# The last layer's end reordered on four engines: a gate product in halves, late gates in other PSUM banks

## The chip, the cores and the metric

One Trainium2 chip, all 8 of its cores. Each core computes its own 4 of 32 sequences and no core talks to another. The metric is the device time in microseconds of the slowest core, from one launch.

## The reference

The input x is 32 sequences of 64 tokens with 256 features. Four sublayers follow each other, each adding to the residual:

```python
x = x + xattn0(layernorm(x), ctx)      # 16 heads of 128, 4 kv heads, rope, context and causal keys
x = x + ffn0(layernorm(x))             # the sum of 8 factor matrices, and a bias
x = x + xattn1(layernorm(x), ctx, seg) # 16 heads, compressed queries and keys, a mask by segment ids
x = x + ffn1(layernorm(x))             # below
```

The change is in the last one (with a few lines ahead of it):

```python
residual = hidden_states
x = _rmsnorm(hidden_states, ln1_w)
attn = _attention(x, Wq, Wk, Wv, Wo)        # 16 heads of 16, causal
mod = MOD_SCALE * jnp.tanh(attn @ A)        # rank 16
h = _rmsnorm(residual, ln2_w)
gate_pre = h @ W_in_base.T + mod * (h @ A) @ B
gate = jax.nn.silu(gate_pre)
up = h @ W_up_base.T
mlp_out = gate * up @ W_down.T              # 1024 hidden features
return residual + mlp_out
```

(hidden_states is the normalized input, so the kernel adds both xres and xn as the residual.)

## The kernel before

A core has 256 tokens, as two token tiles t = 0, 1 of 128 tokens (two sequences each). There is no planner: five engine programs are written out by hand as lists of calls, and semaphores join them. An engine runs its list strictly in order, so a call that waits holds up everything written behind it on its engine. SP issues the loads and stores, POOL (GpSimd) does powers, sums and the low parts of weights, ACT copies out of PSUM and does exponentials and tanh, DVE does the reductions, and PE all products.

Work units of softmax are numbered: 0 to 7 are the first attention, 8 to 11 the second (scores2(0) to scores2(3)), 12 to 15 the small attention of the last layer (scores3(0) to scores3(3); token tile w // 2, half of the heads w % 2). A unit v of the last layer goes: scores3 on PE into the bank s_ps; max1(v) on DVE (L977 a maximum, L980 the subtraction into sq, which frees s_ps and counts arg_done); exp1(v) on ACT (L597); invert1(v) on DVE (L986, L987, L989: sum, reciprocal, product); transpose_probs(v) on PE into t_ps (L1342); probs_out(v) on ACT (L603); attend3(v - 12) on PE into o_ps (L1578). Both units of a token tile accumulate into o_ps, and what comes out is attn @ A. tanh(t) on ACT (L712) and modulation(t) on DVE (L1073 to L1078, four small operations on 16 partitions) make modT, the left operand of the modulation product.

The feed-forward part has four blocks m = 0 to 3: token tile m // 2, half of the 1024 hidden features m % 2. A block goes: up(m), 6 matmuls of 128x512 into up_banks[m] (L113 to L115: low times high, high times low, high times high parts, for 2 chunks c of the 256 features); gate(m), 6 more into gate_banks[m]; modulate(m), one matmul more that closes the same accumulation (L1620); gate_tanh(m) on ACT (L736); gated(m) on DVE (L1095, L1096), which makes act_f; transpose_act(m) on PE (L1630) into act_banks[m]; act_high(m) on ACT (L742) and act_low(m) on DVE (L1102), the high and low parts; down(m) on PE, 12 matmuls of 128x256; add_mlp(t) on DVE and the store on SP close a tile. wb_high on ACT (L722) and wb_low on DVE (L1084) make the two parts of the matrix B that modulate needs.

On POOL, rstd_of(layer, t) (L345) makes the reciprocal deviation that norm_x on DVE (L908) waits for; clear_b (L402) zeroes the tile wb, and its end lets SP load wb and then the down weights; norm_weights (L408, L409) scale the query and key weights of the last layer. clear_b and norm_weights wait for the load of mod_w (L312). x_high (L528) is ACT's copy of the transposed xn.

Each of the eight PSUM banks has a list of users. Of the banks here, before: q_ps[0] and q_ps[1] hold the up products 0 and 1, the gates 0 and 1, the transposed activations 0 and 1 and then the gates 2 and 3; qT_ps and n_ps hold the up products 2 and 3; t_ps and s_ps the transposed activations 2 and 3. So gate(2) waits for act_low(0) and gate(3) for act_low(1).

Of the kernel before, what the change touches and what calls it, by code (L numbers as in the profile page):

```python
# [23 lines left out]
CK = D // P  # L24
# [23 lines left out]
U0, U1, U2, U3 = 0, 8, 12, 16  # L48
# [69 lines left out]
def program(nc, dram):  # L118
    with ExitStack() as ctx:
# [130 lines left out]

        v_banks = [s_ps, o_ps, t_ps, out_ps]

        up_banks, gate_banks = [q_ps[0], q_ps[1], qT_ps[:], n_ps[:]], [q_ps[0], q_ps[1], q_ps[0], q_ps[1]]
        act_banks, down_banks = [q_ps[0], q_ps[1], t_ps[:], s_ps[:]], [out_ps, o_ps]

        def n_half(t):

# [70 lines left out]
        def _(pool):  # L328
# [12 lines left out]
            def rstd_of(layer, t):  # L341
                if layer == 0:
                    pool.wait_ge(s["halves_done"], 1)
                pool.wait_ge(of("var_done", t), layer + 1)
                pool.tensor_tensor(rstd[:, t:t + 1], var[:, t:t + 1], minus_half[:, 0:1], ALU.pow).then_inc(of("rstd_done", t), 1)  # L345
# [24 lines left out]
            def normalize(v, blocks):  # L370
                pool.wait_ge(s["inv_done"], v + 1)
                p = prob[:, v % 2].rearrange("p (b k) -> p b k", b=blocks)
                pool.tensor_tensor(p, p, along(s_inv[:, v % 2, 0:blocks], 2, 512 // blocks), ALU.mult).then_inc(s["pn_done"], 1)  # L373
# [25 lines left out]
            def clear_b():  # L399

                pool.wait_ge(s["mod_in"], 16)
                pool.memset(wb[:], 0.0).then_inc(s["wmul_done"], 1)  # L402
# [64 lines left out]
            rstd_of(1, 0)  # L467
            add_bias(0)
            normalize(7, 4)
            rstd_of(2, 0)  # L470
            clear_b()
            norm_weights(0)
            norm_weights(1)
            rope_add2(0)
# [30 lines left out]
        def _(act):  # L505
# [88 lines left out]
            def exp1(v):  # L594
                act.wait_ge(s["arg_done"], v + 1)
                act.wait_ge(s["t_ready"], v - 1)
                act.activation(prob[:, v % 2], sc, ACT.Exp, scale=SCALE1 if v < U2 else SCALE2).then_inc(s["exp_done"], 1)  # L597

            def probs_out(v):
                act.wait_ge(s["t_ready"], v + 1)  # L600
                if v >= 2:
                    act.wait_ge(s["pv_ready"], v - 1)
                act.activation(probT[:, v % 2], t_ps[:], ACT.Copy).then_inc(s["pt_done"], 1)  # L603
# [104 lines left out]
            def tanh(t):  # L708
                act.wait_ge(s["pv_ready"], U2 + 2 * t + 2)
                for q in range(SPT):  # L710
                    toks = slice(q * SEQ, (q + 1) * SEQ)
                    last = act.activation(th[:, t, toks], o_ps[32 * q:32 * q + RA, t * P + q * SEQ:t * P + (q + 1) * SEQ], ACT.Tanh)  # L712
                last.then_inc(of("tanh_done", t), 1)
# [6 lines left out]
            def wb_high():  # L720
                act.wait_ge(s["wb_in"], 48)
                act.activation(wb3[:], wb[:], ACT.Copy).then_inc(s["wbhi_done"], 1)  # L722

            def up_out(m):
                act.wait_ge(s["up_ready"], m + 1)

                act.wait_ge(s["q2_ready"], 8)
                act.activation(up_sb[:, m], up_banks[m], ACT.Copy).then_inc(s["upc_done"], 1)
# [9 lines left out]
            def act_high(m):  # L738
                act.wait_ge(s["atr_ready"], m + 1)
                if m >= 2:  # L740
                    act.wait_ge(s["down_ready"], m - 1)
                act.activation(act_hi[:, m % MH].rearrange("p f n -> p (f n)"), act_banks[m], ACT.Copy).then_inc(s["ahi_done"], 1)  # L742
# [113 lines left out]
            down_high(1)  # L856
            probs_out(12)
            exp1(13)
            up_out(0)
            probs_out(13)  # L860
            down_high(2)
# [2 lines left out]
            down_high(3)  # L864
            queries3(1)
            ha_out(1)
            wb_high()
            u_out(1)
            tanh(0)
            exp1(14)  # L870
# [2 lines left out]
            gate_tanh(0)  # L873
            gate_tanh(1)
            probs_out(15)
            act_high(0)
            tanh(1)
            act_high(1)
            gate_tanh(2)
            gate_tanh(3)  # L880
# [4 lines left out]
        def _(dve):  # L885
# [169 lines left out]
            def rms_rows(t):  # L1055
                dve.wait_ge(of("rrms_done", t), 1)
                dve.wait_ge(of("xn_done", t), 4)
                dve.wait_ge(s["job_ready"], 2)
                dve.tensor_scalar(yh[:, t], xn[:, t], rrms[:, t:t + 1], None, ALU.mult).then_inc(of("yh_done", t), 1)
# [21 lines left out]
            def wb_low():  # L1081

                dve.wait_ge(s["wbhi_done"], 1)
                dve.tensor_tensor(wb3[64:64 + RA], wb[64:64 + RA], wb3[64:64 + RA].bitcast(F32), ALU.subtract).then_inc(s["wb3_done"], 1)  # L1084
# [141 lines left out]
            mean_square(1)  # L1226
            norm_x(3, 1)
            rms_rows(1)
            x_low(3, 1)
            keys3(1)  # L1230
            wb_low()
            modulation(0)
            max1(14)
            invert1(14)
            max1(15)
            invert1(15)
            gated(0)
            gated(1)
            act_low(0)
            modulation(1)  # L1240
            act_low(1)
            gated(2)
            gated(3)
# [6 lines left out]
        def _(pe):  # L1250
# [329 lines left out]
                                         start=half == 0 and k == 0, stop=half == 1 and k == PAIRS - 1, skip_group_check=True)  # L1580
                last.then_inc(s["pv_ready"], 1)

            def normed_columns(out, k, m, stop):

                t, cols = m // MH, slice(m % MH * FH, (m % MH + 1) * FH)
                pe.wait_ge(s["wglo_done"], 4 if k else 8)
                pe.wait_ge(of("xlo_done", t), 2)
                for c in range(CK):
                    last = matmul3(pe, out, (xT_hi[:, c, t], xT_lo[:, c, t]), (wg_hi[:, CK * k + c, cols], wg_lo[:, CK * k + c, cols]),
                                   c == 0, stop and c == CK - 1)  # L1590
                return last
# [10 lines left out]
                        pe.wait_ge(of("ha_done", t), 1)  # L1602
                normed_columns(up_banks[m], 1, m, True).then_inc(s["up_ready"], 1)

            def gate(m):

                if m == 0:
                    pe.wait_ge(s["upc_done"], 1)
                elif m == 1:
                    pe.wait_ge(s["qe_done1"], 1)  # L1610
                    pe.wait_ge(s["k_done1"], 1)
                else:
                    pe.wait_ge(s["alo_done"], m - 1)
                normed_columns(gate_banks[m], 0, m, False)

            def modulate(m):
                t, h = m // MH, m % MH
# [4 lines left out]

            def transpose_act(m):
                pe.wait_ge(s["act_done"], m + 1)
                if m == 2:
                    pe.wait_ge(s["pt_done"], U3)
                if m == 3:
                    pe.wait_ge(s["arg_done"], U3)
                for k in range(FH // P):
                    last = pe.transpose(act_banks[m][:, k * P:(k + 1) * P], act_f[:, m % MH, k * P:(k + 1) * P], ident[:])  # L1630
                last.then_inc(s["atr_ready"], 1)
# [145 lines left out]
            attend3(1)  # L1777
            scores3(2)
            up(2)
            gate(1)  # L1780
            scores3(3)
            transpose_probs(14)
            modulate(0)
            modulate(1)
            up(3)
            attend3(2)
            transpose_probs(15)
            transpose_act(0)
            attend3(3)
            transpose_act(1)  # L1790
            gate(2)
            modulate(2)
            gate(3)
            modulate(3)
            down(0)
            transpose_act(2)
# [86 lines left out]
```

## Time and profile before

| what | us |
|---|---|
| median of 3 runs | 176.26 (174.14 to 176.37) |
| the profiled execution | 174.31 |
| its span on the slowest core, core 4 | 172.3 |
| spans of the 8 cores | 170.9 to 172.3 |
| PE busy in that span | 153.4 (89%) |
| DVE busy | 103.3 (60%) |
| ACT busy | 97.8 (57%) |
| POOL busy | 80.5 (47%) |

The span runs from the first to the last instruction of a core; what the profiled execution has above it lies outside the instructions. The granted clock of TensorE is full in all 40 slices of the span. The last layer's end, which the change reorders, is the stretch from about 134 us on. All rows below are of core 4, in microseconds from the start of its span.

### The profile page before, as it was taken

The numbers are of one execution on the slowest core, as the hardware profiler recorded it, in microseconds if no ns is written. First come the engines' busy times: TensorE is split into PE (matmuls) and PEld (weight loads), VectorE is DVE, ScalarE is ACT, GpSimd is POOL, SyncE is SP. The second block draws the span as 40 slices with busy tenths as digits, with TensorE's granted clock in tenths as the row PEclk, the third lists the DMA queues.
The fourth block names the chain that finished last, engine by engine and source line by source line (L and its number), as shares of the span: only waits on it lengthen the run. The fifth ranks groups of instructions, "written<-read, shape, count | busy, mean of one in ns | idle before, by whom it ended". The sixth has DMA issues, their size and how long they took to land. (4 is left out here: it accounts for less than half of the span.)

```text
span 172.3 us, 3215 instructions; the slowest of 8 cores (170.9 to 172.3 us)
## 1 busy us (share of the span) xinstructions
PE 153.4 (89%) x1072; PEld 113.7 (66%) x1072; DVE 103.3 (60%) x232; ACT 97.8 (57%) x309; POOL 80.5 (47%) x88
## 2 busy tenths in 40 slices
PE   0395999897999999999989988998999989986993
PEld 0232454474887877999778775777777776764893
DVE  0633348897877676334506878359766742779660
ACT  2133567988689487666327566655764377335320
POOL 1226244675687958876547749239120362000000
PEclk9999999999999999999999999999999999999999
DMA  5999999039981212299744000000000000000010
GB/s 147 238 305 321 338 333 204 5 114 321 270 330 67 67 61 61 67 214 304 268 116 175 4 2 0 0 6 0 4 0 0 0 4 0 4 0 0 0 34 30
DMA packets 5615, 19.02 MB, mean 110 GB/s; under 512 B 1040, under 2 KB 1744, under 8 KB 4832
## 3 DMA queue, kind: packets, MB, share of 16 engines
q1 hardware_dynamic: 5456, 18.76, 35.9%
q8 instruction: 9, 0.15, 0.3%
q10 hardware_dynamic: 144, 0.07, 0.1%
q14 instruction: 6, 0.05, 0.1%
HBM read 18.56 MB, written 0.26 MB: 109 GB/s over the span
## 5 line engine op out<-in xcount | busy, mean ns | idle before, releaser
L352 POOL TENSOR_TENSOR rs<-ms,minus_half 128x4 f32<-128x4 f32 x12 | 13.4, 1119 | 12.2 <-DVE ms L931 12.0
L554 ACT ACTIVATE sq<-q_ps 128x128 f32<-128x128 f32 x48 | 12.6, 280 | 6.7 <-PE q_ps L1270 3.5
L603 ACT ACTIVATE probT<-t_ps 128x512 f32<-128x512 f32 x16 | 9.5, 596 | 10.4 <-PE t_ps L1342 10.3
L1368 PE MATMUL out_ps<-wo,att 128*128 128x256 f32 x64 | 15.2, 381 | 0.0
L360 POOL TENSOR_TENSOR qr<-qc,qs 128x512 f32<-128x512 f32 x10 | 12.7, 1268 | 4.1 <-DVE qs L955 4.1
L1368 PEld LDWEIGHTS out_ps<-wo,att 128*128 128x128 f32 x64 | 11.5, 190 | 1.6 <-issue 0.4
L590 ACT ACTIVATE prob<-s_ps,s_bias 128x128 f32<-128x128 f32 x32 | 11.3, 374 | 1.4 <-DVE s_bias L963 1.3
L944 DVE TENSOR_TENSOR qn<-q_ps,rs 128x512 f32<-128x512 f32 x12 | 8.2, 687 | 5.7 <-POOL rs L352 4.7
L364 POOL TENSOR_TENSOR wd_lo<-wd_raw,wd_hi 128x512 fp32r<-128x512 f32 x4 | 5.1, 1264 | 12.6 <-ACT wd_hi L510 12.6
L345 POOL TENSOR_TENSOR rstd<-var,minus_half 128x1 f32<-128x1 f32 x8 | 4.6, 570 | 13.3 <-DVE var L904 13.3
L1342 PE MATMUL t_ps<-ident,prob 128*128 128x128 f32 x64 | 9.9, 276 | 1.0 <-DVE prob L989 1.0
L416 POOL TENSOR_TENSOR wg_lo<-wg_raw,wg_hi 128x512 fp32r<-128x512 f32 x8 | 10.7, 1353 | 0.0
L554 ACT ACTIVATION_READ_ACCUMULATOR sq<-q_ps 128x1 f32 x48 | 10.2, 212 | 0.0
L397 POOL TENSOR_TENSOR qf<-qc,qs 128x256 f32<-128x256 f32 x8 | 6.0, 755 | 8.7 <-DVE qs L1047 8.6
L953 DVE TENSOR_TENSOR qc<-qn,cos_w 128x512 f32<-128x512 f32 x10 | 9.3, 929 | 1.3 <-POOL qr L360 0.9
L373 POOL TENSOR_TENSOR prob<-prob,s_inv 128x512 f32<-128x512 f32 x8 | 8.7, 1089 | 2.9 <-DVE s_inv L971 2.8
L1270 PE MATMUL q_ps<-wq,xT_f 128*128 128x512 f32 x20 | 9.5, 598 | 0.2 <-DVE qn L944 0.2
L380 POOL TENSOR_TENSOR fsum<-fsum,fac 128x512 f32<-128x512 f32 x7 | 8.9, 1269 | 1.5 <-DMA fac<-in_factors 1.5
L597 ACT ACTIVATE prob<-sq 128x512 f32<-128x512 f32 x8 | 5.1, 632 | 7.8 <-DVE sq L980 7.8
L1342 PEld LDWEIGHTS t_ps<-ident,prob 128*128 128x128 f32 x64 | 7.5, 140 | 2.6 <-DVE prob L989 1.3
L1329 PEld LDWEIGHTS s_ps<-keysT,qT 128*128 128x128 f32 x64 | 8.1, 191 | 0.7 <-issue 0.5
L1329 PE MATMUL s_ps<-keysT,qT 128*128 128x128 f32 x64 | 8.5, 276 | 0.0
(231 smaller groups left out, 418.2 us busy)
## 6 DMA issues: line engine op xcount, KB each, us to landing
mla_v<-in_mla_v SPq DMA_DIRECT2D x1, 2560.0 KB, 16.1
wq<-in_wq SPq DMA_DIRECT2D x4, 512.0 KB, 14.1
wo<-in_wo SPq DMA_DIRECT2D x4, 512.0 KB, 17.7
fac<-in_factors SPq DMA_DIRECT2D x7, 256.0 KB, 2.7
mla_q<-in_mla_q SPq DMA_DIRECT2D x1, 1280.0 KB, 7.7
mod_w<-in_mod_w SPq DMA_DIRECT2D x1, 1024.0 KB, 7.6
wg_raw<-in_w_upT SPq DMA_DIRECT2D x1, 1024.0 KB, 11.7
wg_raw<-in_w_inT SPq DMA_DIRECT2D x1, 1024.0 KB, 13.7
```

The source lines that it names most:

```text
L352: pool.tensor_tensor(rs[:, j % 2], ms[:, j % 2], minus_half[:, 0:G], ALU.pow).then_inc(s["rs_done"], 1)
L360: pool.tensor_tensor(qr[:, n % 2], qc[:], qs[:], ALU.add).then_inc(s["radd_done"], 1)
L380: pool.tensor_tensor(fsum[:], fsum[:], fac[:, r % 2], ALU.add).then_inc(s["fadd_done"], 1)
L416: pool.tensor_tensor(wg_lo[:, row, cols], wg_raw[:, row, cols], wg_hi[:, row, cols].bitcast(F32), ALU.subtract).then_inc(s["wglo_done"], 1)
L554: last = act.activation(sq[:, g], q_ps[j % 2][:, g * HD:(g + 1) * HD], ACT.Square, accum_out=ss[:, j % 2, g:g + 1])
L590: last = act.activation(prob[:, b, k * P:(k + 1) * P], s_ps[:, k * P:(k + 1) * P], ACT.Exp, bias=s_bias[:, b, k:k + 1], accum_out=s_sum[:, ...
L603: act.activation(probT[:, v % 2], t_ps[:], ACT.Copy).then_inc(s["pt_done"], 1)
L953: dve.tensor_tensor(qc[:], qn[:, j % 2], along(cos_w[:, k], 1, G), ALU.mult)
L1270: last = pe.matmul(q_ps[j % 2], xT_f[:, c, t], wks[:, c] if kind == "s" else wq[:, g, c], start=c == 0, stop=c == CK - 1)
L1329: pe.matmul(s_ps[:, k * P:(k + 1) * P], qT[:, b, q, 2 * h:2 * h + 2].rearrange("p h t -> p (h t)"), keysT[:, SPT * t + q, g], start=k == 0 ...
L1342: last = pe.transpose(t_ps[:, k * P:(k + 1) * P], prob[:, v % 2, k * P:(k + 1) * P], ident[:])
L1368: last = pe.matmul(out_ps[:, t * D:(t + 1) * D], att0[:, u % 2, h], wo[:, g * HPG + h], start=g == 0 and h == 0, stop=g == G - 1 and h == ...
```

## The change

- PSUM: gates 2 and 3 go to s_ps and t_ps instead of q_ps[0] and q_ps[1]; the transposed activations 2 and 3 go to qT_ps and n_ps instead of t_ps and s_ps. The waits follow: gate(2) waits for the last max1, gate(3) for the last probs_out, and transpose_act(2) and (3) for nothing but their activations.
- PE: scores3(3) goes ahead of gate(1), up(3) ahead of modulate(0) and (1). gate(2) is cut in two: its first 3 matmuls go ahead of attend3(3), the other 3 behind it. attend3(3) goes ahead of transpose_act(0). gate(3) goes ahead of modulate(2).
- ACT: wb_high goes ahead of up_out(0); tanh(1) goes ahead of act_high(0).
- DVE: wb_low goes ahead of x_low(3, 1); modulation(0) behind max1(15); modulation(1) ahead of act_low(0).
- POOL: clear_b goes ahead of rstd_of(2, 0).

No instruction is added or taken away.

```diff
-        up_banks, gate_banks = [q_ps[0], q_ps[1], qT_ps[:], n_ps[:]], [q_ps[0], q_ps[1], q_ps[0], q_ps[1]]
-        act_banks, down_banks = [q_ps[0], q_ps[1], t_ps[:], s_ps[:]], [out_ps, o_ps]
+        up_banks, gate_banks = [q_ps[0], q_ps[1], qT_ps[:], n_ps[:]], [q_ps[0], q_ps[1], s_ps[:], t_ps[:]]
+        act_banks, down_banks = [q_ps[0], q_ps[1], qT_ps[:], n_ps[:]], [out_ps, o_ps]
@@ POOL @@
             normalize(7, 4)
+            clear_b()
             rstd_of(2, 0)
-            clear_b()
             norm_weights(0)
@@ ACT @@
             exp1(13)
+            wb_high()
             up_out(0)
...
             ha_out(1)
-            wb_high()
             u_out(1)
...
             probs_out(15)
+            tanh(1)
             act_high(0)
-            tanh(1)
             act_high(1)
@@ DVE @@
             rms_rows(1)
+            wb_low()
             x_low(3, 1)
             keys3(1)
-            wb_low()
-            modulation(0)
             max1(14)
             invert1(14)
             max1(15)
+            modulation(0)
             invert1(15)
             gated(0)
             gated(1)
+            modulation(1)
             act_low(0)
-            modulation(1)
             act_low(1)
@@ PE @@
-            def normed_columns(out, k, m, stop):
+            def normed_columns(out, k, m, stop, part=None):
...
-                for c in range(CK):
+                for c in range(CK) if part is None else (part,):
...
-            def gate(m):
+            def gate(m, part=None):
...
+                elif m == 2:
+                    pe.wait_ge(s["arg_done"], U3)
                 else:
-                    pe.wait_ge(s["alo_done"], m - 1)
-                normed_columns(gate_banks[m], 0, m, False)
+                    pe.wait_ge(s["pt_done"], U3)
+                normed_columns(gate_banks[m], 0, m, False, part)
...
             def transpose_act(m):
                 pe.wait_ge(s["act_done"], m + 1)
-                if m == 2:
-                    pe.wait_ge(s["pt_done"], U3)
-                if m == 3:
-                    pe.wait_ge(s["arg_done"], U3)
...
             scores3(2)
             up(2)
+            scores3(3)
             gate(1)
-            scores3(3)
             transpose_probs(14)
+            up(3)
             modulate(0)
             modulate(1)
-            up(3)
             attend3(2)
             transpose_probs(15)
+            gate(2, 0)
+            attend3(3)
+            gate(2, 1)
             transpose_act(0)
-            attend3(3)
             transpose_act(1)
-            gate(2)
+            gate(3)
             modulate(2)
-            gate(3)
             modulate(3)
             down(0)
             transpose_act(2)
```

## Rows read from the trace of the kernel before

**Rows 1.** Busy time of each engine in one stretch, with granted clock and DMA

```profile
core 4: us, PE busy (x) PEld busy (x) DVE busy (x) ACT busy (x) POOL busy (x), PEclk, DMA share, GB/s
156.00:159.00 3.00, 2.22 (x28) 1.49 (x26) 2.88 (x5) 1.59 (x4) 0.00 (x0) 1.00 0.00 0
```

**Rows 2.** Timeline of PE: start, duration, operation, count; idle before and its releaser

```profile
145.17 0.38 PE L1555 MATMUL s_ps<-causal,mask_rows 128*128 128x512 bf16 x1
145.48 1.43 PE L1564 MATMUL s_ps<-kd,qm 64*64 64x64 f32 x32
146.84 0.50 PE L113 MATMUL qT_ps<-wg_hi,xT_lo 128*128 128x512 f32 x1
...
149.85 0.38 PE L1555 MATMUL s_ps<-causal,mask_rows 128*128 128x512 bf16 x1
...
155.78 0.66 PE L1342 MATMUL t_ps<-ident,prob 128*128 128x128 f32 x4 [0.43 <-DVE prob L989]
157.11 0.66 PE L1630 MATMUL q_ps<-ident,act_f 128*128 128x128 f32 x4 [0.67 <-DVE act_f L1096]
157.69 0.63 PE L1578 MATMUL o_ps<-probT,u_pairs 128*16 128x64 f32 x16
...
159.17 0.50 PE L113 MATMUL q_ps<-wg_hi,xT_lo 128*128 128x512 f32 x1
...
160.67 0.39 PE L1620 MATMUL q_ps<-wb,modT 128*128 128x512 f32 x1
...
162.62 0.28 PE L113 MATMUL out_ps<-wd_hi,act_lo 128*128 128x256 f32 x1
...
164.05 0.60 PE L1630 MATMUL t_ps<-ident,act_f 128*128 128x128 f32 x4
...
165.91 0.60 PE L1630 MATMUL s_ps<-ident,act_f 128*128 128x128 f32 x4
...
167.92 0.38 PE L113 MATMUL o_ps<-wd_hi,act_lo 128*128 128x256 f32 x1
```

**Rows 3.** Timeline of DVE in the same stretch

```profile
141.45 0.61 DVE L916 SCALAR_TENSOR_TENSOR xT_lo<-n_ps,late,xT_hi 128x128 fp32r<-128x128 f32 x2 [2.20 <-ACT xT_hi L535]
...
145.71 1.22 DVE L1084 TENSOR_TENSOR wb<-wb,wb 16x1024 fp32r<-16x1024 f32 x1 [0.64 <-ACT wb L722]
147.18 0.28 DVE L1073 TENSOR_TENSOR mod<-th,ha 16x128 f32<-16x128 f32 x1 [0.25 <-ACT th L712]
...
148.29 0.69 DVE L977 TENSOR_REDUCE s_max<-s_ps 128x8 f32<-128x512 f32 x1
...
151.36 0.69 DVE L989 TENSOR_TENSOR prob<-prob,s_inv 128x512 f32<-128x512 f32 x1
...
161.73 0.69 DVE L1095 SCALAR_TENSOR_TENSOR silu<-silu,q_ps 128x512 f32<-128x512 f32 x1 [0.90 <-ACT silu L736]
```

**Rows 4.** Timeline of ACT in the same stretch

```profile
137.05 0.60 ACT L728 ACTIVATE up_sb<-q_ps 128x512 f32<-128x512 f32 x1 [2.71 <-PE q_ps L115]
...
144.64 1.04 ACT L722 ACTIVATE wb<-wb 128x1024 fp32r<-128x1024 f32 x1
...
156.48 0.60 ACT L603 ACTIVATE probT<-t_ps 128x512 f32<-128x512 f32 x1 [0.83 <-PE t_ps L1342]
```

**Rows 5.** Timeline around clear_b, all durations of L908, and the load of mod_w

```profile
84.44 0.56 POOL L345 TENSOR_TENSOR rstd<-var,minus_half 128x1 f32<-128x1 f32 x1 [1.92 <-DVE var L904]
84.95 0.95 POOL L402 MEMSET wb<- 128x1024 f32 x1
...
85.04 1.01 DVE L908 TENSOR_SCALAR xn<-xres,mv,rstd 128x256 f32<-128x256 f32 x1 [0.68 <-POOL rstd L345]
...
86.25 0.60 ACT L610 ACTIVATE att<-o_ps 128x512 f32<-128x512 f32 x1 [2.00 <-PE o_ps L1354]
...
L908 DVE TENSOR_SCALAR xn<-xres,mv,rstd x8: 402/414/1008, 6.3 to 137.9; 128x256 f32<-128x256 f32 x8
...
L312 SPq DMA_DIRECT2D mod_w<-in_mod_w x1: 432/432/432, 72.4 to 72.4; - x1
DMA to landing us min/median/max: 7.6/7.6/7.6
```

## Prediction

> **What bounds the kernel now.** I read the page first: PE has the largest busy share, but an average over a program of many short stages says little about its end. So I went to the end in the timelines, engine by engine, and held them against the chain of waits, which runs through the edited stretch without a break. In the last feed-forward stretch PE is not full: between 156 and 159 us it is busy for 2.22 of 3.00 us, while DVE is busy for 2.88 [rows 1]. The gaps of PE end when DVE hands over probabilities or activations, or ACT the copied ones. From 159.17 on PE is dense: third gate product 159.17, its modulation 160.67, the fourth gate product, down(0) at 162.62, the third transposition 164.05, down(1), the fourth transposition 165.91, down(2), and down(3) at 167.92 [rows 2]. The last is released by act_low(3), not by PE. So the end is set twice: by a PE queue that starts its dense part late, and by a fixed tail of 2.01 us from the fourth transposition to down(3). A gain must show as an earlier fourth transposition.
>
> **The change on the path, step by step.** Times are those of the profiled execution on its slowest core, whose span is 172.3 us and which took 174.31 us; new times are my working.
>
> Step 1, DVE takes max1(14) before modulation(0). Scores3(2) end at 145.48 + 1.43 = 146.91 [rows 2], but the maximum starts at 148.29, right behind a modulation that began at 147.18 [rows 3]. Now it starts at 146.96: 1.33 us earlier. The chain maximum, subtraction, exponential, inversion took from 148.29 to 151.36 + 0.69 = 152.05, 3.76 us, so the normalized probabilities are there at 150.72, and the subtraction, which frees s_ps, is done at 148.38.
>
> Step 2, scores3(3) goes before gate(1). It started at 149.85, behind up(2) and gate(1), which fill PE from 146.84, 1.50 us each [rows 2]. Now PE is free after up(2) at 148.34 and the bank at 148.38, so scores3(3) starts at 148.42 and ends 1.74 us later (145.17 to 146.91 for the second unit), at 150.16. DVE is then still at the inversion of unit 14. Max1(15) follows that inversion directly, before and now, so it is 1.33 us earlier too: from 150.64, with two operations of 0.69 us and the hand-over 1.41, to 152.05. The exponential starts at 152.08.
>
> Step 3, what modulation(0) costs at its new place. It lies behind max1(15): 151.97 to 153.05 (1.08 us). Queued behind it on DVE is invert1(15), which could have started at 152.74 and now starts at 153.05; who waits for that is transpose_probs(15). It was 155.78 [rows 2] and becomes 155.78 - 1.33 + 0.30 = 154.75: 1.03 us earlier. PE reaches modulate(0) at 150.09 + 1.50 (gate(1)) + 0.43 (transposition: 164.05 to 165.91 less down(0)'s 1.43) + 1.50 (up(3)) = 153.52, 0.47 us after the modulation is done. So that wait is hidden, and beyond 0.47 us of lateness it costs one for one. Two modulates and attend3(2) then fill PE to about 154.7.
>
> Step 4, attend3(3) goes before transpose_act(0), and half of the third gate product goes into the hole before it. Probs_out(15) started 0.70 us behind its transposition, at 156.48, and takes 0.60 [rows 4]; now it runs from 155.45 to 156.05. Attend3(3) started at 157.69, behind transpose_act(0) at 157.11; now it starts at 156.10, 1.59 us earlier. The half product (0.75 us and up to 0.10 for the change of kind, below) fills 155.18 to 155.98, so it delays nothing. It may do so because it goes into s_ps, free since max1(15); its old bank waited for act_low(0), which is why the old one started at 159.17.
>
> Step 5, PE from there: attend3 0.63, second half 0.80, two transpositions 0.80, gate(3) 1.50, so modulate(2) issues at 156.10 + 3.73 = 159.83 instead of 160.67: 0.84 earlier. Its cover: gated(0) and gated(1) start on DVE at 154.62 and take 2.72, to 157.34; PE asks for the second at 157.93. Tanh(1) needs attend3(3) and ACT is free, so modulation(1) runs from 157.3 to 158.4, 1.4 us ahead of need. act_low(0) comes 2.0 us behind transpose_act(0) (before: 157.11 to 159.17 [rows 2]), at 159.55, and down(0) wants it at 160.30. That modulation(1) stands ahead of act_low(0) costs nothing as act_high(0) is not done before 158.8; if it slips more than 0.75 us, down(0) waits.
>
> Step 6, the third activation. From modulate(2)'s issue to gated(2)'s start took 1.06 (160.67 to 161.73), and gated(2), two DVE operations of 0.69, takes 1.41 [rows 2, 3]. So act_f is ready at 159.83 + 2.47 = 162.30. PE issues modulate(3) and down(0) from 160.06 and has done them by about 161.75; it waits 0.6 us and starts the third transposition at 162.35 instead of 164.05: 1.70 us earlier. The gain doubles here, since in the old order gate(3) stood between modulate(2) and this transposition, and in the new one it stands ahead of both.
>
> Step 7, the tail as before: down(1) and the fourth transposition 1.86 later, at 164.21; gated(3) is done at 163.7. Act_low(3) and down(3) 2.01 later, at 166.22, instead of 167.92. Everything behind is the same work. **Sum of what is gained:** 1.33 by the maximum, less 0.30 for the modulation behind it, is 1.03 at the fourth softmax's transposition; plus 0.56 for the attention that no longer stands behind transpose_act(0) is 1.59; less 0.75 on the way from attend3(3) to modulate(2), which takes 3.73 instead of 160.67 - 157.69 = 2.98 with the other half and a transposition more in it, is 0.84; plus 0.86 from modulate(2) to the third transposition, 2.52 instead of 3.38, is 1.70 us. The execution would take 174.31 - 1.70 = 172.6 us.
>
> **Edits costed at nothing.** wb_high (1.04 us on ACT at 144.64) goes ahead of up_out(0), before which ACT idles 2.71 us [rows 4]; wb is long loaded. u_out(1) and tanh(0) come 1.0 and 0.9 us earlier, needed by modulation(0) only, which now has 5 us. wb_low (1.22 us) goes ahead of x_low(3,1), before which DVE idles 2.20 us [rows 3]. Without that cover each costs its length at most: 1.04 and 1.22.
>
> clear_b (0.95 us) goes ahead of rstd_of(2,0) on POOL. There POOL idles 1.92 us, from 82.52, and it waits for mod_w, issued at 72.4 and landed 7.6 us later, at 80.0 [rows 5]; so it runs from 82.5 to 83.5, and rstd at 84.44 stays. Queued past it are norm_weights (which start 0.95 us earlier) and, on SP, the wb and w_down loads, released 2.4 us earlier; the only loads in flight beside them are the gate weights', whose first reader is gate_weights(0) on ACT, behind queries2 in program order. There is a side effect. The xn that this rstd releases, at 85.04, took 1.01 us where the median of eight is 0.41, and lay beside the memset, which ended at 84.95 + 0.95 = 85.90; xn ended at 86.05 [rows 5]. What stands beside it now is norm_weights: a small wa_s and then wqk_s, which I count as long as the memset. If xn gets its turn first, it ends near 85.5 and gives nothing, because x_high(2,0) stands behind attention0_out(6) on ACT, at 86.25 with 0.60; if it has to sit out wqk_s too, it ends near 86.3, transposition and copy follow, and the chain loses about 0.15. I take 0; bounds a loss of 0.15 and 0. The Trainium skill (SBUF — State Buffer, Who interferes with whom) has the rule that a DVE operation of this kind and a GpSimd one exclude each other, for a whole instruction; by that rule either order may come, and the 1.01 us of the trace agrees with it.
>
> Not shown by itself is what PE pays for the two more changes between kinds of matmul that the halves bring: nothing at least, and at most 0.43 us each, a whole transposition with both of its changes. One lies in a hole and one on the path; I take 0.05 to 0.1 (four transpositions pass in 0.43 with two changes among them), and keep 0.43 for the range. Gates into s_ps and t_ps instead of q_ps: the same matmul in other banks, 0.
>
> **Rivals.**
> A. Smaller gain: one of the close meetings slips, as DVE is almost without a gap from 149 to 158. modT(0) has 0.47 us to spare, gated(1) 0.6, act_low(0) 0.75, the half product 0.1. If modulation(0) is kept waiting or attend3(3) starts 0.5 to 1 later, modulate(2) moves as much: gain 0.6 to 1.2, 173.1 to 173.7. For it: DVE's 2.88 of 3.00 [rows 1].
> B. No change: the tail's own chain of ACT and DVE decides whatever PE does. It would need gated(2) to be no earlier; against it, its start follows modulate(2) within 1.06 us both times. 174.3.
> C. Slower: clear_b waits for mod_w. Rstd(2,0) starts at 84.44, so mod_w must land by 84.44 - 0.95 = 83.5 at the latest; it lands 3.5 us before [rows 5]. Beyond that, rstd, xn and all behind wait one for one. It decides against the change from a landing 3.5 + 1.7 = 5.2 us later, 85.2 us; say at 87, 176.1 by the profiled execution. It would have to take over 12.5 us instead of 7.6; for it speaks only that the loads of the same stretch share the engines.
> D. Larger gain: the switches cost nothing and PE's 0.6 us wait of step 6 shrinks: 2.1 us, 172.2.
>
> **How the numbers follow.** The median of the runs shown is 176.26 (174.14 to 176.37), 1.95 above the profiled execution. Taking 1.70 from it gives 174.5, which I forecast as the median; executions like the profiled one would be at 172.6. Chances: forecast (1.3 to 2.0 us gained) 0.60, A 0.20, B 0.08, C 0.05, D 0.07. The range must hold both levels of the runs: from 174.14 less 2.1, 172.0, to 176.4, where a median of 176.26 meets no gain; this leaves out most of C and little else. The likeliest case alone is 172.1 to 175.1. Two per cent, about what a measurement of this kernel can tell from no change, is 3.5 us: no case but noise reaches it on the fast side (0.04), C and noise on the slow side (0.04), within 0.92.
>
> **What would show it.** Counted on the slowest core and shifted by its own start of scores3(2) (145.17): the maximum 1.8 us behind that start (before 3.1); transpose_probs(15) 9.6 (10.6); attend3(3) 10.9 (12.5); modulate(2) 14.7 (15.5); third transposition 17.2 (18.9) with about 0.6 us of PE idle before it, ended by act_f; down(3) 21.0 (22.7). Everything up to scores3(2) unchanged within 0.2 us, xn(2,0) shorter than 1.01. Wrong if PE waits for modT before modulate(0), or for act_low before down(0), or if rstd's release is mod_w.

## The result, and the profile after

The changed kernel takes 173.08 us (median of 20 runs), the kernel before in the same series 175.45. The ratio is 0.9893, with a 95% interval from 0.986 to 0.9927: faster by about 1.9 us, or 1.1%. (The ratio leaves out disturbed runs of both, such as one near 194 us in each series.)

Spans and clocks of the changed kernel's profiled execution, per core:

```profile
core 3: 172.2 us, clock 0.990
core 4: 170.3 us, clock 1.000
```

The slowest core is one whose TensorE clock was lower for a while (0.50 between 18 and 20 us, long ahead of the edited stretch). All comparisons below are therefore between cores whose clock is full in the last stretch, and are counted from the start of scores3(2) on that core: 145.17 before [rows 2], 144.93 on core 4 after. In that count down(3) starts at the same time on all cores of one kernel, within 0.02 us in these two profiles and within 0.05 us in the later ones, so differences of 0.1 us can be read.

The timeline of PE, core 4, after:

```profile
144.93 0.38 PE L1555 MATMUL s_ps<-causal,mask_rows 128*128 128x512 bf16 x1
...
154.52 0.66 PE L1342 MATMUL t_ps<-ident,prob 128*128 128x128 f32 x4
154.93 0.48 PE L113 MATMUL s_ps<-wg_hi,xT_lo 128*128 128x512 f32 x1
...
155.87 0.63 PE L1578 MATMUL o_ps<-probT,u_pairs 128*16 128x64 f32 x16
156.42 0.50 PE L113 MATMUL s_ps<-wg_hi,xT_lo 128*128 128x512 f32 x1
...
158.02 0.48 PE L113 MATMUL t_ps<-wg_hi,xT_lo 128*128 128x512 f32 x1
...
159.50 0.40 PE L1622 MATMUL s_ps<-wb,modT 128*128 128x512 f32 x1
...
159.96 0.28 PE L113 MATMUL out_ps<-wd_hi,act_lo 128*128 128x256 f32 x1
...
162.02 0.66 PE L1628 MATMUL qT_ps<-ident,act_f 128*128 128x128 f32 x4 [0.47 <-DVE act_f L1096]
...
163.94 0.60 PE L1628 MATMUL n_ps<-ident,act_f 128*128 128x128 f32 x4
...
165.96 0.39 PE L113 MATMUL o_ps<-wd_hi,act_lo 128*128 128x256 f32 x1
```

| us behind the start of scores3(2) | before | forecast | after |
|---|---|---|---|
| maximum of unit 14 | 3.12 | 1.8 | 1.79 |
| transpose_probs(15) | 10.61 | 9.6 | 9.59 |
| attend3(3) | 12.52 | 10.9 | 10.94 |
| modulate(2) | 15.50 | 14.7 | 14.57 |
| third transposition | 18.88 | 17.2 | 17.09 |
| fourth transposition | 20.74 | 19.0 | 19.01 |
| down(3) | 22.75 | 21.0 | 21.03 |

What to see in the rows: the half product at 154.93 lies between transpose_probs(15) and attend3(3), the other half (156.42) behind it, and gate(3) at 158.02 stands ahead of modulate(2) at 159.50. The third transposition waits for act_f: down(0) is issued from 159.96, and 1.43 us later PE has nothing to issue until 162.02. (That is a wait of 0.63 us by the issue times; the 0.47 in the brackets counts from the end of the last matmul.) The tail from the fourth transposition (163.94) to down(3) (165.96) is 2.02 us (before 2.01).

The DVE side, core 4, after:

```profile
139.08 1.22 DVE L1084 TENSOR_TENSOR wb<-wb,wb 16x1024 fp32r<-16x1024 f32 x1
141.21 0.61 DVE L916 SCALAR_TENSOR_TENSOR xT_lo<-n_ps,late,xT_hi 128x128 fp32r<-128x128 f32 x2 [0.92 <-ACT xT_hi L535]
...
146.72 0.69 DVE L977 TENSOR_REDUCE s_max<-s_ps 128x8 f32<-128x512 f32 x1 [1.89 <-PE s_ps L1564]
...
151.72 0.27 DVE L1073 TENSOR_TENSOR mod<-th,ha 16x128 f32<-16x128 f32 x1
```

The maximum (146.72) no longer has the modulation in front of it; that starts at 151.72, behind max1(15). wb_low (139.08) fills the gap before x_low(3,1), which still starts when ACT releases it.

Busy time in the stretch that answers to [rows 1], shifted by the start of scores3(2):

```profile
core 4: us, PE busy (x) PEld busy (x) DVE busy (x) ACT busy (x) POOL busy (x), PEclk, DMA share, GB/s
155.76:158.76 3.00, 3.00 (x31) 2.52 (x31) 2.49 (x8) 1.38 (x5) 0.00 (x0) 1.00 0.00 0
```

PE is now full where it was busy for 2.22 of 3.00 us, and DVE has some room again (2.49 instead of 2.88).

Around clear_b, all engines, core 4, after:

```profile
82.13 0.95 POOL L402 MEMSET wb<- 128x1024 f32 x1
...
84.11 0.56 POOL L345 TENSOR_TENSOR rstd<-var,minus_half 128x1 f32<-128x1 f32 x1 [1.03 <-DVE var L904]
...
84.64 0.22 POOL L408 TENSOR_TENSOR wa_s<-late 128x16 f32<-128x16 f32 x1
...
84.71 1.30 DVE L908 TENSOR_SCALAR xn<-xres,mv,rstd 128x256 f32<-128x256 f32 x1 [0.68 <-POOL rstd L345]
84.82 1.04 POOL L409 TENSOR_TENSOR wqk_s<-mod_w,late 128x512 f32<-128x512 f32 x1
...
86.97 0.68 PE L1445 MATMUL n_ps<-xT_f,late 128*96 128x128 f32 x4 [0.47 <-ACT xT_f L528]
```

The memset now runs at 82.13, long before rstd. But xn takes 1.30 us, not 1.01 or less: it ends at 86.01, 0.15 us behind the wqk_s at 84.82. In [rows 5] it ended 0.15 us behind the memset. From the start of rstd(2,0), compress(0) starts 2.86 us later instead of 2.74, on each of the eight cores of either profile, within 0.01 us. From compress(0) to scores3(2) both kernels take 57.95 to 58.00 us, so these 0.12 us are the only loss ahead of the last stretch.

### The profile page after: what moved, and what is told of

Same layout as the page of the kernel before. It is cut to its first block and busy times, and to the rows that moved or that the text cites. A ratio compares the mean times of both kernels' runs of the same rounds, so it can differ in the third digit from the quotient of the medians.

```text
span 172.2 us, 3214 instructions; the slowest of 8 cores (169.2 to 172.2 us)
## 1 busy us (share of the span) xinstructions
PE 153.5 (89%) x1072; PEld 113.9 (66%) x1072; DVE 103.3 (60%) x232; ACT 97.8 (57%) x309; POOL 80.9 (47%) x88
## 5 line engine op out<-in xcount | busy, mean ns | idle before, releaser
L931 DVE TENSOR_SCALAR ms<-ss 128x4 f32<-128x4 f32 x12 | 3.5, 292 | 8.6 <-ACT sq L554 8.5
```

## Experiments

Down(3) in each run, on cores at full clock in this stretch, in us behind the start of scores3(2): before 22.75, changed 21.03. x5, x8 and x9 were executed once each, so only their traces speak.

**x1: the new ACT and DVE lists alone**, in the kernel before.

```diff
 kernel before: PE list, banks and POOL list unchanged
-ACT and DVE lists of the kernel before
+ACT and DVE lists of the changed kernel
```

> The old PE order, the old banks and the old POOL order, with the new ACT and DVE lists alone. My theory (the moves only pay together, as each list is cut to the other): modulation(0) now lies behind max1(15), and in the old PE order modulate(0) stands ahead of up(3), attend3(2) and transpose_probs(15), so PE waits for it. max1(14) is 1.3 us earlier, but scores3(3) still stands behind gate(1), so max1(15) starts near 151.6 instead of 152.0, modulation(0) ends near 154.0, and modulate(0) issues there instead of at 152.5. attend3(3) about 0.3 us later than before, act_low(0) behind modulation(1) and so 1.8 us later; gate(2) waits for it. Sum: 1.5 to 2 us slower than before, about 1.01. Rival (DVE's order is what was gained, by the 1.33 us of the maximum; PE's list only follows): about 1 us faster than before, 0.994.

PE on core 2, whose clock stayed full:

```profile
150.55 0.66 PE L1342 MATMUL t_ps<-ident,prob 128*128 128x128 f32 x4
153.21 0.71 PE L1620 MATMUL q_ps<-wb,modT 128*128 128x512 f32 x2 [2.00 <-DVE modT L1078]
...
160.14 0.50 PE L113 MATMUL q_ps<-wg_hi,xT_lo 128*128 128x512 f32 x1 [1.78 <-DVE act_lo L1102]
```

PE waits 2.00 us for the modulation that stands behind max1(15) while its own order wants it first, and 1.78 us for act_low(0). Down(3) at 24.51, that is 1.76 us later than before, within the 1.5 to 2 I had. The maximum was at 1.78, as early as in the changed kernel, and bought nothing. But the time went up by more than those 1.8 us: the ratio is 1.0248 (1.0172 to 1.0323), 4.3 us. The rest goes with the clock. Busy times and granted clock (PEclk, third figure from the end) of core 5, two microseconds a row:

```profile
core 5: us, PE busy (x) PEld busy (x) DVE busy (x) ACT busy (x) POOL busy (x), PEclk, DMA share, GB/s
...
149.00:151.00 2.00, 1.93 (x37) 1.51 (x36) 1.14 (x3) 0.00 (x0) 0.00 (x0) 1.00 0.00 0
151.00:153.00 2.00, 0.10 (x1) 0.00 (x0) 1.85 (x7) 0.96 (x2) 0.00 (x0) 0.76 0.00 0
153.00:155.00 2.00, 1.89 (x5) 1.55 (x6) 1.93 (x4) 1.36 (x3) 0.00 (x0) 0.50 0.00 0
155.00:157.00 2.00, 2.00 (x11) 1.16 (x11) 1.93 (x4) 0.00 (x1) 0.00 (x0) 0.50 0.00 0
```

From 151 to 153 us PE did 0.10 us of work, waiting for the modulation, and the granted clock went to 0.50, that is 1.2 instead of 2.4 GHz, from 153 to 157 us. It fell again in the second wait. There down(3) came at 28.45, on core 0 with one fall at 26.03, on core 2 without any at 24.51. Seven of eight cores had such a fall in this stretch, none in the profile before. So the new order costs 1.76 us, and what the slowest core loses beyond that goes with the falls. The link between wait and fall is read from these rows, and no run here varied the wait alone.

**x2: the new PE order and banks alone**, with the old ACT, DVE and POOL lists.

```diff
 changed kernel: PE list and banks unchanged
-ACT, DVE and POOL lists of the changed kernel
+ACT, DVE and POOL lists of the kernel before
```

> The new PE order and banks with the old ACT, DVE and POOL lists. My theory: max1(14) is late again (3.1 us behind the start of scores3(2)), so PE idles 1.4 us ahead of scores3(3) and 0.4 are won at attend3(3); but tanh(1) stands behind act_high(0) and modulation(1) behind act_low(0), so modulate(2) waits for modT until about 1.2 us later than before and act_low(1) is in the way of gated(2); the third transposition is about 0.3 us later than before. Sum: 0.2 to 0.5 us slower than before, 1.002. Rival (banks and gate halves are what was gained, as gates 2 and 3 no longer wait for act's parts): 0.8 to 1.7 us faster, 0.992.

PE on core 6, at full clock:

```profile
149.54 0.38 PE L1555 MATMUL s_ps<-causal,mask_rows 128*128 128x512 bf16 x1 [1.36 <-DVE sq L980]
...
156.99 0.63 PE L1578 MATMUL o_ps<-probT,u_pairs 128*16 128x64 f32 x16
...
161.43 0.47 PE L1622 MATMUL s_ps<-wb,modT 128*128 128x512 f32 x1 [0.64 <-DVE modT L1078]
...
164.03 0.66 PE L1628 MATMUL qT_ps<-ident,act_f 128*128 128x128 f32 x4 [0.47 <-DVE act_f L1096]
```

Down(3) at 23.11, 0.36 us later than before; ratio 1.0092 (1.0047 to 1.0136). Attend3(3) does come 0.4 us earlier (12.14), and then modulate(2) waits for modT, which tanh(1) and modulation(1) make behind act's parts. So the banks and the halves won nothing without the other lists. Here, too, the time shows more than the trace at full clock. On core 4 the same wait ahead of scores3(3), 1.35 us there, was followed by a fall of the clock (the columns as above):

```profile
148.00:150.00 2.00, 0.75 (x15) 0.55 (x17) 1.27 (x3) 0.63 (x1) 0.00 (x0) 1.00 0.00 0
150.00:152.00 2.00, 1.93 (x27) 1.58 (x24) 1.93 (x4) 0.00 (x0) 0.00 (x0) 0.81 0.03 8
152.00:154.00 2.00, 2.00 (x7) 1.50 (x7) 1.27 (x3) 0.63 (x1) 0.00 (x0) 0.50 0.00 0
```

and down(3) came at 24.72 there.

**x3: modulation(0) ahead of max1(14) again**, in the changed kernel.

```diff
+            modulation(0)
             max1(14)
             invert1(14)
             max1(15)
-            modulation(0)
             invert1(15)
```

> The changed kernel with one move undone: modulation(0) on DVE ahead of max1(14) again. My theory: modulation(0) takes 1.1 us at 145.9 to 147.1 on core 4 and now starts 0.9 us earlier than in the kernel before, because wb_high is out of ACT's way. So the maximum starts near 147.1 instead of 146.7: only 0.35 us later, and invert1(15) no longer has the modulation in front of it (0.3 us back). Net at attend3(3) and at the end: 0 to 0.1 us slower than the changed kernel, ratio to before 0.989 to 0.990. That would mean that moving wb_high and wb_low made most of the 1.33 us, and not the order of the two on DVE. Rival (the order of maximum and modulation makes the 1.33 us, as the prediction's step 1 has it): 1.0 us slower than the changed kernel, 0.995.

DVE on core 4, with scores3(2) starting at 144.03:

```profile
145.12 0.28 DVE L1073 TENSOR_TENSOR mod<-th,ha 16x128 f32<-16x128 f32 x1 [1.19 <-ACT th L712]
...
146.22 0.69 DVE L977 TENSOR_REDUCE s_max<-s_ps 128x8 f32<-128x512 f32 x1
```

Down(3) at 21.32: 0.29 us slower than the changed kernel, neither my 0 to 0.1 nor the rival's 1.0. (The ratio, 0.9944 from 0.9903 to 0.9985, can't tell these apart.) The maximum starts at 2.19, only 0.40 us later, since tanh(0) is ready 0.92 us earlier without wb_high in front of it. I had counted on 0.30 us coming back, as invert1(15) no longer stands behind the modulation. PE on the same core shows why only 0.11 do:

```profile
152.80 0.63 PE L1622 MATMUL q_ps<-wb,modT 128*128 128x512 f32 x2
153.36 0.63 PE L1578 MATMUL o_ps<-probT,u_pairs 128*16 128x64 f32 x16
153.91 0.66 PE L1342 MATMUL t_ps<-ident,prob 128*128 128x128 f32 x4
```

Scores3(3) and all behind it on PE are 0.41 us late, modulate(0) and attend3(2) follow without a gap, and transpose_probs(15) is now held by PE's own queue, at 9.88, not by its probabilities.

**x9: both moves of the wb parts undone**, in the changed kernel.

```diff
@@ ACT @@
-            wb_high()
             up_out(0)
...
             ha_out(1)
+            wb_high()
             u_out(1)
@@ DVE @@
-            wb_low()
             x_low(3, 1)
             keys3(1)
+            wb_low()
```

> The changed kernel with both moves of the wb parts undone: wb_high behind ha_out(1) on ACT, wb_low behind keys3(1) on DVE; modulation(0) stays behind max1(15). x3 put modulation(0) first and lost only 0.29 us, as the wb moves had made its start 0.92 us earlier. My theory: either of the two edits does most of it, so undoing the wb moves alone costs nothing either: wb_low then runs from 0.5 to 1.8 us behind the start of scores3(2), just ahead of the maximum at 1.79, u_out(1) ends just ahead of up(2); the maximum at 1.78 to 1.85 and down(3) at 21.03 to 21.1. Rival (the wb moves carry the most of the 1.33 us by themselves): the maximum at 2.5 or later, down(3) at 21.5 or later.

DVE on core 6, with scores3(2) starting at 144.58:

```profile
145.12 1.22 DVE L1084 TENSOR_TENSOR wb<-wb,wb 16x1024 fp32r<-16x1024 f32 x1 [0.65 <-ACT wb L722]
146.37 0.69 DVE L977 TENSOR_REDUCE s_max<-s_ps 128x8 f32<-128x512 f32 x1
```

The maximum at 1.79, down(3) at 21.03: nothing is lost, as forecast. wb_low just fits ahead of the maximum. Together with x3: either edit alone brings the maximum to 2.19 or to 1.79 from 3.12; with modulation(0) moved, the wb moves are worth nothing.

**x4: tile 1's pair back**, in the changed kernel.

```diff
@@ ACT @@
-            tanh(1)
             act_high(0)
+            tanh(1)
@@ DVE @@
-            modulation(1)
             act_low(0)
+            modulation(1)
```

> The changed kernel with tile 1's pair back: act_high(0) ahead of tanh(1) on ACT, act_low(0) ahead of modulation(1) on DVE. My theory: tanh(1) then waits for act_high(0), modulation(1) runs 2.1 us later, modT is ready about 0.75 us after PE wants modulate(2), and that comes out whole at the third transposition (17.8 us behind the start of scores3(2) instead of 17.1) and at the end: ratio to before 0.993 to 0.994. Rival (PE's 0.6 to 0.7 us wait ahead of the third transposition absorbs it): within 0.1 us of the changed kernel, 0.989.

PE on core 0, with scores3(2) starting at 143.91:

```profile
159.29 0.47 PE L1622 MATMUL s_ps<-wb,modT 128*128 128x512 f32 x1 [0.66 <-DVE modT L1078]
...
161.90 0.66 PE L1628 MATMUL qT_ps<-ident,act_f 128*128 128x128 f32 x4 [0.48 <-DVE act_f L1096]
```

modulate(2) at 15.38, behind a wait of 0.66 us for modT; third transposition at 17.99, still with 0.48 us of waiting for act_f; down(3) at 21.92. So 0.89 us slower than the changed kernel, 0.1 to 0.2 more than I had; ratio to before 0.9917 (0.9876 to 0.9959). PE's wait ahead of the third transposition absorbs nothing of it: it hangs on modulate(2) itself.

**x5 and x6: gate(2) in one piece**, behind or ahead of attend3(3), in the changed kernel.

```diff
@@ x5 @@
             transpose_probs(15)
-            gate(2, 0)
             attend3(3)
-            gate(2, 1)
+            gate(2)
             transpose_act(0)
@@ x6 @@
             transpose_probs(15)
-            gate(2, 0)
+            gate(2)
             attend3(3)
-            gate(2, 1)
             transpose_act(0)
```

> The changed kernel with gate(2) in one piece behind attend3(3). My theory: the hole ahead of attend3(3) stays empty, and the three matmuls that filled it stand on PE's way to modulate(2): attend3(3) still 10.94 us behind the start of scores3(2), modulate(2) 0.7 us later (15.2 to 15.3 instead of 14.57), the third transposition at 17.8, down(3) at 21.7. Rival (PE waits 0.6 us ahead of the third transposition anyway, so the half saves nothing): third transposition at 17.1.

PE in x5, core 3, with scores3(2) starting at 144.63:

```profile
155.57 0.63 PE L1578 MATMUL o_ps<-probT,u_pairs 128*16 128x64 f32 x16 [0.69 <-ACT probT L603]
...
159.90 0.40 PE L1622 MATMUL s_ps<-wb,modT 128*128 128x512 f32 x1
```

The hole ahead of attend3(3) is back (0.69 us), modulate(2) at 15.27, third transposition at 17.80, down(3) at 21.72. As forecast: having half of the product in the hole saves 0.69 us against having the whole one behind attend3(3).

> The changed kernel with gate(2) in one piece ahead of attend3(3). My theory: attend3(3) comes 0.55 us later (11.5 instead of 10.94 behind the start of scores3(2)), but PE has no hole and one change between kinds of matmul less, so modulate(2) issues at 14.3 instead of 14.57; modulation(1) is done at about 13.7, still ahead of it. Down(3) at 20.8 instead of 21.03: 0.25 us faster than the changed kernel, and the cut in halves would then be worth nothing against the whole product at the same place. Rival (attend3(3) sets the end, so half a product is all that fits ahead of it): 0.55 us slower, down(3) at 21.6.

In x6 attend3(3) came at 11.57, modulate(2) at 14.46 and down(3) at 20.93: 0.10 us faster than the changed kernel where I had 0.25, and not 0.55 slower. The ratio to before is 0.989 (0.9815 to 0.9965), which can't resolve that. What counts is that the hole is filled, not by how much, and by the trace the cut in halves buys nothing over the whole product at the same place. A late attention costs nothing as long as modulation(1) is ready before modulate(2).

**x8: clear_b behind rstd_of(2,0) again**, in the changed kernel.

```diff
-            clear_b()
             rstd_of(2, 0)
+            clear_b()
             norm_weights(0)
```

> The changed kernel with clear_b behind rstd_of(2,0) again. My theory (the GpSimd operation that runs beside xn decides how long xn sits, and here wqk_s, which starts 0.71 us behind rstd's start, lasts longer than the memset): xn back from 1.30 to 1.01 us, compress(0) back from 2.86 to 2.74 us behind the start of rstd(2,0), everything behind 0.1 us earlier. Rival (the new place is neutral or a gain, the 1.30 is chance): xn 1.30 or 0.41, compress at 2.86 or earlier than 2.74.

All engines, core 3:

```profile
83.88 0.56 POOL L345 TENSOR_TENSOR rstd<-var,minus_half 128x1 f32<-128x1 f32 x1 [1.92 <-DVE var L904]
84.39 0.95 POOL L402 MEMSET wb<- 128x1024 f32 x1
...
84.48 1.01 DVE L908 TENSOR_SCALAR xn<-xres,mv,rstd 128x256 f32<-128x256 f32 x1 [0.67 <-POOL rstd L345]
...
86.62 0.68 PE L1445 MATMUL n_ps<-xT_f,late 128*96 128x128 f32 x4 [0.64 <-ACT xT_f L528]
```

xn is back at 1.01 us, compress(0) at 2.74 behind rstd's start. The move of clear_b costs 0.12 us, and its new place is the cause: x7, x11 and x12, which have clear_b back too, show the 1.01 us on all eight cores, and x10, which has not, 1.29 to 1.30.

**x7 and x11: modulate(2) ahead of gate(3)**, with clear_b back (that edit, the one of x8, is left out of the diff); x10 is the changed kernel beside x11 on the same chip. On PE this undoes one move of the change, as the kernel before also had modulate(2) ahead of gate(3).

```diff
             transpose_act(1)
-            gate(3)
             modulate(2)
+            gate(3)
             modulate(3)
```

> The changed kernel with modulate(2) ahead of gate(3) on PE, and clear_b behind rstd_of(2,0) again. My theory: modulate(2) then waits only for modT, at 13.15 behind the start of scores3(2), instead of issuing at 14.57 behind gate(3). DVE takes act_low(0) and act_low(1) meanwhile and starts gated(2) at about 15.0 instead of 15.63; the third transposition at 16.5 instead of 17.09, down(3) at 20.45 instead of 21.03: 0.6 us. clear_b gives back 0.1. Ratio to before 0.985. Rival (DVE's act_low keeps gated(2) where it is, or PE's wait for modT pushes gate(3) and down(0) back as much): 0 to 0.1 us.

PE in x7, and the DVE operation that finishes act_f for the third transposition, core 4, with scores3(2) starting at 144.55:

```profile
157.87 0.47 PE L1622 MATMUL s_ps<-wb,modT 128*128 128x512 f32 x1
...
160.04 0.69 DVE L1096 SCALAR_TENSOR_TENSOR act_f<-silu,qT_ps 128x512 f32<-128x512 f32 x1
...
161.24 0.60 PE L1628 MATMUL qT_ps<-ident,act_f 128*128 128x128 f32 x4
...
165.12 0.39 PE L113 MATMUL o_ps<-wd_hi,act_lo 128*128 128x256 f32 x1
```

modulate(2) at 13.32, third transposition at 16.69, now with no wait before it: act_f is ready at 160.73, 0.51 us before PE gets there behind down(0). Down(3) at 20.57, 0.46 us faster than the changed kernel (clear_b plays no part in that count: x8 has 21.03); I had 0.6, because I had not seen that down(0) would end last. The ratio was 0.9899 (0.9835 to 0.9964), so I ran it again beside the changed kernel.

> The changed kernel again, beside the two rearranged ones on the same chip. Ratio to before 0.988 to 0.991; down(3) 21.03 us behind the start of scores3(2).

> The kernel of x7 again (modulate(2) ahead of gate(3), clear_b back), since its interval did not tell it from the changed kernel. By the traces it is 0.46 + 0.12 = 0.58 us faster than the changed kernel: ratio to before 0.985 to 0.988, median 0.4 to 0.8 us below that of the changed kernel. Rival (the trace's 0.58 us do not show in the time): the same as the changed kernel.

All kernels took longer on this chip (before: 176.84), with a mean granted clock near 0.98 on nearly every core, from falls in the first third of the span, so only the comparison within it counts. The changed kernel: median 174.46, ratio to before 0.9879 (0.9835 to 0.9923). The rearranged one: 174.28, ratio 0.9859 (0.9821 to 0.9896). The traces repeat themselves to 0.01 us (21.03 and 20.57). The order of the two ratios fits the traces; the intervals overlap, so the time alone does not prove it.

**x12: gate(3) in halves around modulate(2)**, gate(2) whole ahead of attend3(3), clear_b back (again left out of the diff).

```diff
-            gate(2, 0)
+            gate(2)
             attend3(3)
-            gate(2, 1)
             transpose_act(0)
             transpose_act(1)
-            gate(3)
+            gate(3, 0)
             modulate(2)
+            gate(3, 1)
             modulate(3)
```

> The kernel of x7 with gate(2) whole ahead of attend3(3) and gate(3) cut in two around modulate(2). My theory: attend3(3) at 11.57 as in x6, modT for tile 1 at 13.8 behind the start of scores3(2), which the first half of gate(3) now covers; DVE does act_low(0) and act_low(1) from 13.8 to 15.1 and gated(2) from 15.1, so the third transposition starts at 16.55 instead of 16.70 and down(3) at 20.4 instead of 20.57: 0.15 us faster than x7. Rival (modulation(1) later on DVE pushes act_low and gated(2) back further, as DVE is full there): third transposition at 16.8 or later, no gain over x7.

Modulate(2) at 13.95, third transposition at 16.62 and down(3) at 20.50: 0.07 us faster than x7 where I had 0.15. Median 173.96, ratio 0.9859 (0.9817 to 0.9902), the same as x11 within the measurement. Of the orders tried this is the earliest by the trace, 0.53 us ahead of the changed kernel in this stretch, with another 0.12 us by clear_b.

## Why the prediction came out as it did

**The gain and where it comes from.** Steps 1, 3, 4 and 7 are in the table at 0.05 us or better. From scores3(2) to down(3) the trace shows 22.75 - 21.03 = 1.72 us where the steps summed to 1.70; less the 0.12 us of clear_b the change is worth 1.60 us in the traces. That is inside the interval of the ratio, which spans 1.3 to 2.5 us of 175.45. That 1.72 and 1.70 lie so close is in part luck, as the small misses below cancel.

**Steps that missed.**
- clear_b was taken as 0 and costs 0.12 us. It was the bound that I had and didn't take. I had written that xn would become shorter than 1.01 us; it became 1.30. By the Trainium skill (SBUF — State Buffer, Who interferes with whom) a tensor_scalar on DVE can run in a mode that contends with GpSimd, and then one of the two operations is blocked for the whole of the other. The traces agree with that: before, after and in x8, xn ends 0.15 us behind the GpSimd operation beside it. The section also says that whoever issues first gets its way, and there the trace after differs: xn starts at 84.71 by the record, while the small wa_s is running, and wqk_s at 84.82, yet wqk_s is done first.
- Scores3(3) started at 3.35, not 3.25. It cost nothing, as max1(15) waits for DVE.
- Step 6 explained its part wrongly, though the sum holds. It booked 0.86 us as gained by having gate(3) ahead of modulate(2). x7 puts gate(3) back behind it: the way from modulate(2) to the third transposition is then 3.37 us again, as before, but modulate(2) itself comes 1.25 us earlier, and down(3) 0.46 us earlier. So this move alone loses 0.46 us; the gain came in spite of it.
- Step 5: modulate(2) at 14.57 instead of 14.66. The gain there is 0.93 us, not 0.84; 0.06 of that is given back behind the third transposition, where down(1) and the fourth transposition take 1.92 instead of 1.86 us.
- The two changes between kinds of matmul: x6 against the changed kernel shows 0.10 us for the cut of gate(2) and the small hole together, within what I had taken. It also means that the cut, which the prediction counted on, was not needed.
- The level: I forecast 174.5 from the median of 3 runs, 176.26. The median of 20 runs of the same kernel was 175.45, and the changed one's 173.08, so 0.81 of the 1.42 us by which I missed lies in the level. The medians differ by 2.37 us and not by 1.70, but the interval above covers both. The forecast for the execution near the fast end was 172.6; the lowest of the 20 is 172.38.

**The rivals.** A, a close meeting that slips, did not happen, but x4 shows its price: one pair out of order is 0.89 us. B is refuted by x4 and x5, where a later modulate(2) came out whole at the end. x7 shows the limit: modulate(2) 1.25 us earlier gave only 0.46 at the end, as PE's own queue then came last. C did not occur: rstd started 0.23 us behind the start of var (83.88), as before. D neither: the wait before the third transposition was 0.6 us, as forecast, and is only gone in x7, x11 and x12.

**What each part is worth, by undoing it.** Tile 1's pair 0.89; the half product against a whole one behind 0.69, and against a whole one ahead -0.10; the order of maximum and modulation 0.29; the wb moves 0.00; gate(3) ahead of modulate(2) -0.46; clear_b -0.12. So by the traces three of the edits made the kernel slower than it had to be. The figures don't add up to 1.60, and x1 and x2 say why: either half of the change by itself is slower than the kernel before (by 1.76 and 0.36 us at full clock). My sum followed a single path with all edits in place and came out right in total for that path; it must not be read as a price list of the edits. The banks weren't undone by themselves: without them gate(2) must wait for act_low(0), which is another order of the lists. Nor were the moves of scores3(3), up(3) and attend3(3) on PE undone one by one.

## What to carry to other kernels

Where several engines run hand-written lists, follow the new order engine by engine with durations from the trace; that came within 0.02 us over a stretch of 23 us. A right sum does not show that each edit helps, though. Move the lists together, and judge a part by undoing it in the finished order, not by adding it to the old one. When a wait in front of PE can't be removed, put work into it that is needed later anyway; here a whole product did as well as half of one. And start a long chain on other engines as soon as its inputs allow: putting modulate(2) ahead of gate(3), where the kernel before had it, gave another 0.46 us for one line.

## What the runs showed of the hardware

A wait of PE can cost more than its length. In x1 waits of about 2 us, and in x2 one of 1.36 us, were followed on seven and on four of the eight cores by a granted clock of 0.50, for some 3 us on most of these cores and some 7 on core 5 of x1, and down(3) came 1.5 to 3.9 us later on those cores than on one of the same run at full clock. Other cores of the same execution with the same wait kept the full clock, so the wait alone does not settle where it falls, and what else does stays open. Neither the profile before nor the one after, where PE waits at most 0.7 us at a time in this stretch, shows a fall there on any core.

A GpSimd operation of 128x512 that starts 0.11 us behind the start of a DVE tensor_scalar of 128x256 still holds it up, when a small GpSimd operation was running at that start: wa_s runs from 84.64 to 84.86, xn "starts" at 84.71, wqk_s at 84.82, and xn ends 0.15 us behind wqk_s. An operation's place on POOL is thus part of the cost of the DVE operation beside it, even where neither waits for the other by a semaphore.
